# A three-layer decoder on one Trainium2 core: one block instead of three, with the next layer's first loads inside the last steps of the layer before

## The chip, the cores and the metric

The kernel runs on 1 core of one Trainium2 chip. Its time is the device time of one execution, in microseconds (us). The core has five engines with a queue each: PE (TensorE, matrix products), DVE (VectorE), ACT (ScalarE), POOL (GpSimd) and SP (SyncE). In this kernel SP issues every DMA. The engines run by themselves and meet only at semaphores: an instruction that waits holds back all that stands behind it in its own queue.

## The reference, cut to what matters

Sixteen sequences of 256 rows by 512 pass through three layers, each of which ends in a residual sum and a layer norm.

```python
# shapes: x (16, 256, 512), ctx_512 (16, 256, 256)
# layer 1: gated delta rule, 4 heads, chunks of 64
h = silu(conv4(x)); q, k = l2norm(h @ Wq), l2norm(h @ Wk); v = h @ Wv; beta = sigmoid(h @ Wb)
for chunk: A = tril(kb @ kc.T, -1); U = solve(eye + A, v*beta - kb @ S)
           o = q @ S + tril(q @ k.T) @ U;  S = S + k.T @ U
x1 = layernorm(x + (rmsnorm(o) * norm_w * silu(h @ Wg)) @ Wo)
# layer 2: cross attention over ctx_512, 16 heads of 32
q = x1 @ Wq + bq; k, v = ctx @ Wk + bk, ctx @ Wv + bv
x2 = layernorm(x1 + softmax(q @ k.T / sqrt(32)) @ v @ Wo + bo)
# layer 3: feed-forward, 2048 wide, with fp8 (4 exponent, 3 mantissa bits) operands in the second product
out = layernorm(x2 + fp8(relu(x2 @ w1.T + b1)) @ fp8(w2).T + b2)
```

Products of layers 1 and 2, and the first of layer 3, are computed as three matrix products: each operand is split into a high part (`_hi`, made by ACT as a rounded copy) and a low part (`_lo`, the rest, subtracted by DVE or POOL), and hi*hi + hi*lo + lo*hi is summed (`three_pass`, lines 92 to 94). So each weight is loaded by DMA into a staging buffer, copied to its high part by ACT (`weight_high`, `w1_high`) and subtracted to its low part by DVE (`weight_low`, `w1_low`) before its first use.

## The kernel before

`decoder` (line 2101) calls `delta_layer`, `cross_layer` and `ffn_layer`. Each has its own buffers, semaphores and its own `nc.Block()`. At the end of a block every engine comes to a barrier, and SP reaches it only when the last stores of the layer have landed (lines 349 and 350 for layer 1). Only then does the next block begin, so all buffers of the next layer can lie where those of the last one lay.

Between layers the data go through HBM: `x1_scratch` and `x2_scratch`, sixteen slices each. A layer reads a slice at its start and stores one at the end of each step.

Inside a layer the work is software-pipelined by batch. `step(b, par, ahead, ...)` does the main part of batch `b`, the projections of `b + 2`, the attention maxima or the gram products of `b + 1`, and (in layer 1) the end of `b - 1`. `ahead` says how many batches still follow; in the last step it is 0, and the step has much less in it. The order in each queue is the order in which the code is written. `after(eng, signal, b)` waits until `signal` has been raised for batch `b`, and `Signal.open` raises each signal by two batches at the start.

The start of layer 2 before: SP issues the loads of the first input `c_xr`, the identity, the weights of K, Q, V and O in five pieces, the contexts `c_cx` and some small vectors (lines 1302 to 1316). PE transposes `c_xr` (L1351), projects keys, queries and values of batches 0 and 1. The keys and queries, split in high and low parts, are then spread over partitions by 24 DMAs from SBUF to SBUF per batch (`stack_keys` L1281, `stack_queries` L1288), into `c_kst` and `c_qst`. ACT's `high` (L1546) for the queries of batch 1 waits until the stacked queries of batch 0 have landed, since it overwrites the buffer they come from. PE then computes the bias product `c_bv_rows` (L1474), which needs a PSUM bank that ACT frees after that.

The start of layer 3 before: SP loads `f_xr`, the identity, eight pieces of w1 of 512 KB (`f_stage`), small vectors, and eight pieces of w2. PE transposes `f_xr` in two halves (L1912); ACT and DVE split each half (L1972, L2018), DVE's subtraction of the first half frees the banks for the second, and after the second PE starts the first product (L92 to L94 on `f_w`).

## Time and profile before

| what | value |
|---|---|
| median of 3 runs | 1840.36 us (1838.08 to 1842.65) |
| the profiled execution | 1837.18 us, of which the span of the profile is 1835.4 us |
| PE busy | 1699.9 us (93%) |
| weight loads on PE | 1326.0 us (72%) |
| DVE busy | 1105.1 us (60%) |
| ACT busy | 646.6 us (35%) |
| POOL busy | 409.9 us (22%) |
| mean granted clock of PE | 0.97 of full speed |

The page cuts the span into 40 slices of 46 us. PE's busy share is 0.9 or more in most, and lower in the first, in the slices around 650 to 700 us and in those around 1300 to 1340 us. These are the two places where one layer ends and the next begins. In the row of the granted clock the same slices stand out.

Times in the rows are us from the start of the span. In an order-of-time row the first number is the start, the second the length, and the bracket gives the idle time of the engine before it and what ended it. A granted clock of 1.00 is 2.4 GHz and 0.50 is 1.2 GHz.

### The profile page before, as it was taken

To read this page: it belongs to the slowest core of one execution; us is meant where nothing else is said; L and a number is where in the kernel's file an instruction comes from. 1 tells how busy PE (TensorE), PEld (TensorE's weight loads), DVE (VectorE), ACT (ScalarE), POOL (GpSimd) and SP (SyncE) were. 2 spreads that over 40 slices of the span, in tenths; PEclk is the share of its full clock that TensorE was granted. 3 is DMA by queue.
4 is the path that set the end of the run, shared out by engine and by line. 5 is a ranking of instruction groups with operands and counts; after the bars stand their busy time and mean duration, and the time that the engine had idled before them with its cause. 6 is when DMAs were issued, how large, how long until landed. Compare 5 with 4: busy or idle time off the path is not lost. (4 is left out here: it accounts for less than half of the span.)

```text
span 1835.4 us, 36093 instructions
## 1 busy us (share of the span) xinstructions
PE 1699.9 (93%) x12392; PEld 1326.0 (72%) x12392; DVE 1105.1 (60%) x2233; ACT 646.6 (35%) x1369; POOL 409.9 (22%) x650
## 2 busy tenths in 40 slices
PE   4699999999999976899999999999689999999998
PEld 4587787877787756677787778777466777777775
DVE  5677677877777634677777777777434323331333
ACT  4344454444544324344434443443231111111110
POOL 2243343443333322222212221222100000000000
PEclk8899999999999988899999999999789999999999
DMA  5012121121121107345354535453061011101100
GB/s 160 20 35 50 43 54 41 43 65 41 42 54 30 44 25 225 88 122 139 98 132 121 138 98 132 122 137 81 35 226 46 1 46 46 46 0 46 46 23 23
DMA packets 164442, 136.08 MB, mean 74 GB/s; under 512 B 64576, under 2 KB 134400, under 8 KB 164352
## 3 DMA queue, kind: packets, MB, share of 16 engines
q1 hardware_dynamic: 164352, 135.02, 27.0%
q8 instruction: 40, 0.66, 0.2%
q14 instruction: 50, 0.41, 0.1%
HBM read 56.78 MB, written 27.33 MB: 46 GB/s over the span
## 5 line engine op out<-in xcount | busy, mean ns | idle before, releaser
L2027 DVE TENSOR_SCALAR f_hq<-f_bank,f_b 128x512 fp8e4<-128x512 f32 x64 | 48.0, 751 | 279.5 <-PE f_bank L94 279.5
L92 PE MATMUL f_bank<-f_xt_hi,f_w 128*128 128x512 f32 x512 | 204.1, 399 | 1.7 <-DVE f_xt_lo L2018 1.7
L93 PE MATMUL f_bank<-f_xt_lo,f_w 128*128 128x512 f32 x512 | 203.7, 398 | 0.0
L94 PE MATMUL f_bank<-f_xt_hi,f_w 128*128 128x512 f32 x512 | 202.9, 396 | 0.0
L1645 DVE TENSOR_REDUCE c_mx<-c_bank 128x2 f32<-128x512 f32 x256 | 165.2, 686 | 35.1 <-PE c_bank L1395 35.1
L1981 ACT ACTIVATE f_hq<-f_bank,f_b 128x512 fp8e4<-128x512 f32 x64 | 44.0, 687 | 359.5 <-PE f_bank L94 359.5
L1560 ACT ACTIVATE c_pt<-c_bank 128x512 f32<-128x512 f32 x256 | 132.2, 614 | 90.2 <-PE c_bank L1412 90.2
L1660 DVE RECIPROCAL c_rec<-c_bank 128x256 f32<-128x256 f32 x64 | 112.5, 1758 | 54.1 <-PE c_bank L1428 52.4
L92 PEld LDWEIGHTS f_bank<-f_xt_hi,f_w 128*128 128x128 f32 x512 | 96.7, 189 | 26.5 <-issue 2.1
L2093 POOL TENSOR_SCALAR f_va<-f_mv 128x1 f32<-128x1 f32 x32 | 8.2, 258 | 476.6 <-DVE f_mv L2044 476.6
L1941 PE MATMUL f_bank<-f_w,f_hq 128*128 128x512 fp8e4 x512 | 113.0, 379 | 1.1 <-DVE f_w L2070 1.1
L93 PEld LDWEIGHTS f_bank<-f_xt_lo,f_w 128*128 128x128 f32 x512 | 96.7, 189 | 23.4
L94 PEld LDWEIGHTS f_bank<-f_xt_hi,f_w 128*128 128x128 f32 x512 | 96.6, 189 | 23.1
L1395 PE MATMUL c_bank<-c_kst,c_qst 96*128 96x256 f32 x512 | 97.6, 308 | 6.6 <-DVE c_mx L1645 4.3
L1412 PE MATMUL c_bank<-c_qst,c_kst 98*128 98x256 f32 x512 | 88.8, 305 | 4.3 <-DMA c_qst<-c_m_lo 3.9
L1941 PEld LDWEIGHTS f_bank<-f_w,f_hq 128*128 128x128 fp8e4 x512 | 50.0, 98 | 58.5 <-issue 1.6
L1412 PEld LDWEIGHTS c_bank<-c_qst,c_kst 98*128 98x128 f32 x512 | 69.4, 193 | 31.4 <-ACT c_pt L1560 24.6
L1395 PEld LDWEIGHTS c_bank<-c_kst,c_qst 96*128 96x128 f32 x512 | 76.2, 199 | 21.1 <-DVE c_mx L1645 18.7
L823 DVE SCALAR_TENSOR_TENSOR d_acc<-d_xt,d_taps,d_acc 128x256 f32<-128x256 f32 x192 | 84.1, 503 | 6.9 <-ACT d_acc L641 6.9
L94 PE MATMUL c_bank<-c_xt_hi,c_w_q 128*128 128x256 f32 x256 | 72.4, 283 | 0.0
L93 PE MATMUL c_bank<-c_xt_lo,c_w_q 128*128 128x256 f32 x256 | 72.4, 283 | 0.0
L92 PE MATMUL c_bank<-c_xt_hi,c_w_q 128*128 128x256 f32 x256 | 72.4, 283 | 0.0
(222 smaller groups left out, 4165.3 us busy)
## 6 DMA issues: line engine op xcount, KB each, us to landing
c_kst<-c_k_hi SPq DMA_DIRECT2D x128, 128.0 KB, 2.3
c_qst<-c_q_hi SPq DMA_DIRECT2D x128, 128.0 KB, 3.4
d_xt<-in_xt SPq DMA_DIRECT2D x16, 518.0 KB, 3.7
d_xn<-in_x SPq DMA_DIRECT2D x16, 512.0 KB, 3.9
x_scratch<-d_x SPq DMA_DIRECT2D x16, 512.0 KB, 3.7
c_xr<-x_scratch SPq DMA_DIRECT2D x16, 512.0 KB, 5.4
c_kst<-c_k_lo SPq DMA_DIRECT2D x64, 128.0 KB, 2.3
c_qst<-c_q_lo SPq DMA_DIRECT2D x64, 128.0 KB, 3.3
```

The lines of the kernel that those rows point to most:

```text
L92: pe.matmul(out, lhi, rhi, start=first, stop=False)
L93: pe.matmul(out, lhi, rlo, start=False, stop=False)
L94: return pe.matmul(out, llo, rhi, start=False, stop=last)
L823: dve.scalar_tensor_tensor(acc[:, k, :], xt[par][:, k, t:t + L], taps[:, k, t:t + 1], acc[:, k, :], ALU.mult, ALU.add).then_inc(conv.sem, 1)
L1395: last = pe.matmul(bank[2 + h % 2][:, c * L:(c + 1) * L], qst[par][0:STACK, h, c * P:(c + 1) * P], kst[par][0:STACK, h, :], start=True, st ...
L1412: last = pe.matmul(bank[h % GH][:, c * L:(c + 1) * L], kst[par][0:FULL, h, c * P:(c + 1) * P], qst[par][0:FULL, h, :], start=True, stop=True)
L1560: act.activation(pt[:, h % SLOTS, :], bank[h % GH][:, :], ACT.Exp, scale=SCALE).then_inc(exps.sem, 1)
L1645: dve.tensor_reduce(mx[:, :, h:h + 1].rearrange("p c o -> p (c o)"), bank[2 + h % 2][:, :].rearrange("p (c n) -> p c n", c=NC), AX.X, ALU. ...
L1660: dve.reciprocal(rec[:, :], bk_[:, L:2 * L]).then_inc(recs.sem, 1)
L1941: last = pe.matmul(bank[4 + n % 2][:, :], hq[:, m, n * P:(n + 1) * P], w2[:, m, :], start=m == 0, stop=m == MT - 1)
L1981: act.activation(hq[:, m, :], bank[m % 4][:, :], ACT.Relu, bias=b1[:, m:m + 1], saturate=False).then_inc(hq_s.sem, 1)
L2027: dve.tensor_scalar(hq[:, m, :], bank[m % 4][:, :], b1[:, m:m + 1], 0.0, ALU.add, ALU.max, saturate=False)\
```

## The change

The three blocks become one. Each layer function now returns its five engine programs, the signals to open, the signals that the next layer must watch (`ends`) and a second, short set of programs called `early`. `decoder` writes for each engine the three layers' programs one after the other; in a late step of layers 1 and 2 each engine calls `following`, the next layer's `early` program. There is no barrier between layers; in its place stand waits on single signals of the layer before. All semaphores live for the whole kernel, and all are opened at the very start.

The buffers of layers 2 and 3 are laid out anew, so that what is loaded early lies on buffers of the previous layer that are no longer used. To save room the staging buffer of a weight now lies where its low part is written afterwards (`in_place`; in layer 3 `f_stage` lies on `w1[1]`), so DVE's subtraction reads and writes the same place. The number and shape of the matrix products do not change.

```diff
-        block = ctx.enter_context(nc.Block())
-        @block.sync
-        def _(sp):
+        def sync(sp, following):                       # layer 1
...
                 if ahead:
                     blocks_back(plus(b, 1))
+                if ahead == 1:
+                    following(sp)
                 if behind:
                     store(plus(b, -1), 1 - par)
...
                 copy_u(b, 1, u[:, 0, :], bank[4][:, :])
+                if not ahead:
+                    following(act)
                 copy_u(b, 4, u[:, 1, :], bank[4][:, :])
...
                 rest_of_v(b, par)
+                if not ahead:
+                    following(dve)
...
                 place_32(b)
+                if not ahead:
+                    following(pool)
...
+        def early_sync(sp):                            # of layer 2
+            after(sp, before["conv"], LAST)
+            load_weight(sp, 0)
+            after(sp, before["h_los"], LAST)
+            sp.dma_start(cx[0][:, :, :], io["ctxt"][0]...).then_inc(cx_in[0], 16)
+            after(sp, before["proj_k"], LAST)
+            load_weight(sp, 1)
+            after(sp, before["norms"], LAST)
+            sp.dma_start(ident[:, :], io["ident"]).then_inc(ident_in, 16)
+            after(sp, before["proj_v"], (B // 2 - 1, 0))
+            for i in range(2):
+                sp.wait_ge(before["x1_out"][i], 32)
+                sp.dma_start(xr[i][:, :, :], io["x1"][i]...).then_inc(xr_in[i], 16)
+            sp.dma_start(cx[1][:, :, :], io["ctxt"][1]...).then_inc(cx_in[1], 16)
+            ...                                        # bk, bq
+            after(sp, before["proj_v"], LAST)
+            load_weight(sp, 2)
+        def early_scalar(act):
+            weight_high(act, 0)
+            weight_high(act, 1)
+            after(act, before["proj_v"], LAST)
+            context_high(act, (0, 0), 0)
+        def early_vector(dve):
+            weight_low(dve, 0)
+            weight_low(dve, 1)
+        def early_gpsimd(pool):
+            after(pool, before["proj_v"], LAST)
+            context_low(pool, (0, 0), 0)
...
+            for i in range(2):                         # layer 2, SP, after layer 1's last store
+                sp.wait_ge(before["x1_out"][i], 16 * (B // 2 + 1))
+            load_weight(sp, 3)
+            load_weight(sp, 4)
             sp.dma_start(consts[:, :], io["consts"]).then_inc(late_in, 16)
...
+        def early_sync(sp):                            # of layer 3, called in layer 2's last step
+            ...                                        # waits on layer 2's products and stacks
+            sp.dma_start(ident[:, :], io["ident"]).then_inc(ident_in, 16)
+            ...                                        # consts, b1
+            for i, n in enumerate(w1_piece):           # all eight pieces of w1
+                sp.dma_start(stage[:, :, n], io["w1t"][:, n]...).then_inc(w1_in[i], 16)
+                if i == 1:                             # and x2 of batches 0 and 1
+                    ...
+        def early_scalar(act):
+            w1_high(act, 0)
+            w1_high(act, 1)
+        def early_vector(dve):
+            w1_low(dve, 0)
+            w1_low(dve, 1)
...
+    with ExitStack() as keep:
+        delta = delta_layer(nc, io, keep)
+        cross = cross_layer(nc, io, keep, delta.ends)
+        ffn = ffn_layer(nc, io, keep, cross.ends)
+        block = keep.enter_context(nc.Block())
```

What this does to the order of instructions, at three places. First SP's queue of DMAs where layer 1 ends. Before, from the last block of small transfers of layer 1 (`d_xc`) over its last three stores (`x_scratch<-d_x`) and the barrier:

```order
L317 DMA d_xc<-inv_scratch 128x8x16 [waits d_inv_out]
L321 DMA x_scratch<-d_x 128x2x512 [waits d_x1] x3
L100 UNCONDITIONAL_BRANCH [waits d_x1_out1,d_x1_out0]
L1259 UNCONDITIONAL_BRANCH [waits barrier_Pool_Activation_PE_DVE_SP_release]
L1302 DMA c_xr<-x_scratch 128x2x512
L1303 DMA c_ident<-in_ident 128x128
L1263 DMA c_pt<-in_w_k 128x2x512
L1305 DMA c_cx<-in_ctxt 128x2x256
L1263 DMA c_pt<-in_w_q 128x4x512
L1307 DMA c_bk<-in_bk 128x4
L1308 DMA c_bq<-in_bq 128x4
L1263 DMA c_x<-in_w_v 128x2x512
```

And in the changed kernel, from the row behind `d_xc` on:

```order
L1282 DMA c_st_w_k<-in_w_k 128x2x512 [waits d_conv]
L1288 DMA c_cx<-in_ctxt 128x2x256 [waits d_h_los]
L1282 DMA c_st_w_q<-in_w_q 128x4x512 [waits d_proj_k]
L1292 DMA c_ident<-in_ident 128x128 [waits d_norms]
L1296 DMA c_xr<-x_scratch 128x2x512 [waits d_x1_out0,d_proj_v]
L1296 DMA c_xr<-x_scratch 128x2x512 [waits d_x1_out1]
L1297 DMA c_cx<-in_ctxt 128x2x256
L1298 DMA c_bk<-in_bk 128x4
L1299 DMA c_bq<-in_bq 128x4
L1282 DMA c_st_w_v<-in_w_v 128x2x512 [waits d_proj_v]
L330 DMA x_scratch<-d_x 128x2x512 [waits d_x1] x3
L1282 DMA c_pt<-in_w_o 128x2x512 [waits d_x1_out0,d_x1_out1]
```

Ten loads of layer 2 have moved ahead of the last three stores of layer 1 (those of batches 13 to 15), the barrier and its branches are gone, and the first load behind the stores (a half of the O weight) waits for both store semaphores. Behind it, not shown, come the other half, consts, bv, bo and ones as before, and then the stacking of keys (`c_kst`).

Second, DVE in the last step of layer 1, from the state copy `d_s` to the gate. Before:

```order
L895 TENSOR_TENSOR d_s<-d_bank,d_own_head 128x512 [waits d_tail]
L928 TENSOR_TENSOR d_x<-d_bank,d_xn 128x512 [waits d_x1_out0,d_xn_in0,d_wo]
L930 BN_STATS d_stats<-d_x 128x6 [waits d_y]
L933 BN_AGGR d_mv<-d_stats 128x2 [waits d_y]
L901 TENSOR_TENSOR d_v<-d_v,d_bank 128x512 [waits d_vc,d_tail]
L905 TENSOR_REDUCE d_om<-d_att 128x4 [waits d_osqs]
L928 TENSOR_TENSOR d_x<-d_bank,d_xn 128x512 [waits d_wo]
L930 BN_STATS d_stats<-d_x 128x6 [waits d_y]
L933 BN_AGGR d_mv<-d_stats 128x2 [waits d_y]
L911 TENSOR_TENSOR d_att<-d_bank,d_sgw 128x512 [waits d_om,d_sgs,d_osqs]
```

Changed:

```order
L899 TENSOR_TENSOR d_s<-d_bank,d_own_head 128x512 [waits d_tail]
L932 TENSOR_TENSOR d_x<-d_bank,d_xn 128x512 [waits d_x1_out0,d_xn_in0,d_wo]
L934 BN_STATS d_stats<-d_x 128x6 [waits d_y]
L937 BN_AGGR d_mv<-d_stats 128x2 [waits d_y]
L905 TENSOR_TENSOR d_v<-d_v,d_bank 128x512 [waits d_vc,d_tail]
L1322 TENSOR_TENSOR c_w_k<-c_st_w_k,c_w_k 128x1024 [waits c_w_his]
L1322 TENSOR_TENSOR c_w_q<-c_st_w_q,c_w_q 128x2048 [waits c_w_his]
L909 TENSOR_REDUCE d_om<-d_att 128x4 [waits d_osqs]
L932 TENSOR_TENSOR d_x<-d_bank,d_xn 128x512 [waits d_wo]
L934 BN_STATS d_stats<-d_x 128x6 [waits d_y]
L937 BN_AGGR d_mv<-d_stats 128x2 [waits d_y]
L915 TENSOR_TENSOR d_att<-d_bank,d_sgw 128x512 [waits d_om,d_sgs,d_osqs]
```

The low parts of the K and Q weights of layer 2 have moved between the correction of `d_v` and the sum of squares `d_om` of layer 1's last batch.

Third, DVE where layer 2 ends, from the last product of the attention (`c_o`) over the residual sums (`c_x`) on. Before:

```order
L1663 TENSOR_TENSOR c_o<-c_bank,c_rec 128x256 [waits c_o_los,c_recs]
L1668 TENSOR_TENSOR c_x<-c_bank,c_x 128x512 [waits c_x_bo,c_wo_mm]
L1670 BN_STATS c_stats<-c_x 128x6 [waits c_y]
L1673 BN_AGGR c_mv<-c_stats 128x2 [waits c_y]
L1668 TENSOR_TENSOR c_x<-c_bank,c_x 128x512 [waits c_x_bo,c_wo_mm]
L1670 BN_STATS c_stats<-c_x 128x6 [waits c_y]
L1673 BN_AGGR c_mv<-c_stats 128x2 [waits c_y]
L1677 TENSOR_SCALAR c_x<-c_x,c_mv,c_rs 128x512 [waits c_rss] x2
L1139 UNCONDITIONAL_BRANCH
L2008 UNCONDITIONAL_BRANCH [waits barrier_Pool_Activation_PE_DVE_SP_release]
L2053 TENSOR_TENSOR f_w<-f_stage,f_w 128x4x256 [waits f_w_his]
L2018 TENSOR_TENSOR f_xt_lo<-f_bank,f_xt_hi 128x2x256 [waits f_xt_his,f_up_mm]
```

Changed:

```order
L1712 TENSOR_TENSOR c_o<-c_bank,c_rec 128x256 [waits c_o_los,c_recs]
L1942 TENSOR_TENSOR f_w<-f_stage,f_w 128x4x256 [waits f_w_his] x2
L1717 TENSOR_TENSOR c_x<-c_bank,c_x 128x512 [waits c_x_bo,c_wo_mm]
L1719 BN_STATS c_stats<-c_x 128x6 [waits c_y]
L1722 BN_AGGR c_mv<-c_stats 128x2 [waits c_y]
L1717 TENSOR_TENSOR c_x<-c_bank,c_x 128x512 [waits c_x_bo,c_wo_mm]
L1719 BN_STATS c_stats<-c_x 128x6 [waits c_y]
L1722 BN_AGGR c_mv<-c_stats 128x2 [waits c_y]
L1726 TENSOR_SCALAR c_x<-c_x,c_mv,c_rs 128x512 [waits c_rss] x2
L2081 TENSOR_TENSOR f_xt_lo<-f_bank,f_xt_hi 128x2x256 [waits f_xt_his,f_up_mm]
```

Two of the eight low parts of w1 have moved ahead of layer 2's last residual sums; the transposed input's low part now stands right behind the last norm.

## Rows read from the trace of the kernel before

**Rows 1.** By stretch: us, busy us of PE PEld DVE ACT POOL, clock, DMA share, GB/s

```profile
1330.00:1335.00 5.00, 0.00 (x0) 0.00 (x0) 0.00 (x0) 0.00 (x0) 0.00 (x0) 0.50 0.95 336
```

**Rows 2.** In order of time, PE, first boundary: start us, us, line, operation

```profile
685.35 0.40 PE L94 MATMUL d_bank<-d_w_o,d_at_lo 128*128 128x512 f32 x1
...
696.44 1.97 PE L1351 MATMUL c_bank<-c_ident,c_xr 128*128 128x128 f32 x8 [10.70 <-DMA c_ident<-in_ident]
...
707.11 0.28 PE L92 MATMUL c_bank<-c_xt_hi,c_w_q 128*128 128x256 f32 x1
```

**Rows 3.** In order of time, the DMA queue of SP, first boundary

```profile
692.70 0.38 SPq L1302 DMA_DIRECT2D c_xr<-x_scratch  x1
...
698.53 0.89 SPq L1263 DMA_DIRECT2D c_pt<-in_w_o  x1
...
702.27 0.53 SPq L1316 DMA_DIRECT2D c_ones<-in_ones  x1
...
709.08 0.74 SPq L1281 DMA_DIRECT2D c_kst<-c_k_hi  x1
```

**Rows 4.** DMA issues, 636 to 760 us: count, KB each, median us to landing

```profile
x_scratch<-d_x SPq DMA_DIRECT2D x3, 512.0 KB, 2.8
```

**Rows 5.** In order of time, ACT, first boundary

```profile
668.58 0.60 ACT L717 ACTIVATE d_u<-d_bank 128x512 f32<-128x512 f32 x1 [5.86 <-PE d_bank L512]
...
699.20 1.06 ACT L1571 ACTIVATE c_w_k<-c_pt 128x1024 fp32r<-128x1024 f32 x1 [5.35 <-DMA c_pt<-in_w_k]
...
702.51 1.91 ACT L1571 ACTIVATE c_w_q<-c_pt 128x2048 fp32r<-128x2048 f32 x1 [0.76 <-DMA c_pt<-in_w_q]
...
727.87 1.57 ACT L1546 ACTIVATE c_q_hi<-c_bank,c_bq 128x256 fp32r<-128x256 f32 x4 [5.43 <-DMA c_qst<-c_q_lo]
```

**Rows 6.** In order of time, DVE, first boundary

```profile
666.64 0.69 DVE L901 TENSOR_TENSOR d_v<-d_v,d_bank 128x512 f32<-128x512 f32 x1
...
670.10 0.69 DVE L905 TENSOR_REDUCE d_om<-d_att 128x4 f32<-128x512 f32 x1 [2.77 <-ACT d_att L722]
...
688.73 0.55 DVE L937 TENSOR_SCALAR d_x<-d_x,d_mv,d_rs 128x512 f32<-128x512 f32 x1 [0.77 <-POOL d_rs L1031]
```

**Rows 7.** DVE and POOL operations with two inputs in SBUF, alone and together

```profile
14.95 2.35 POOL L1036 TENSOR_TENSOR d_h_lo<-d_acc,d_h_hi 128x1024 fp32r<-128x1024 f32 x1 [10.69 <-DMA d_normw<-in_norm_w]
...
15.75 3.70 DVE L952 TENSOR_TENSOR d_w_v<-d_v,d_w_v 128x2048 fp32r<-128x2048 f32 x1 [1.73 <-ACT d_w_v L734]
...
700.29 1.23 DVE L1683 TENSOR_TENSOR c_w_k<-c_pt,c_w_k 128x1024 fp32r<-128x1024 f32 x1 [11.01 <-ACT c_w_k L1571]
...
704.45 2.29 DVE L1683 TENSOR_TENSOR c_w_q<-c_pt,c_w_q 128x2048 fp32r<-128x2048 f32 x1 [1.74 <-ACT c_w_q L1571]
...
717.08 1.27 POOL L1743 TENSOR_TENSOR c_cx_lo<-c_cx,c_cx_hi 128x512 fp32r<-128x512 f32 x1 [7.29 <-ACT c_cx_hi L1527]
```

**Rows 8.** In order of time, PE, where the bias product starts

```profile
730.39 1.88 PE L1474 MATMUL c_bank<-c_pt,c_bv_rows 128*128 128x512 f32 x4
```

**Rows 9.** In order of time, ACT, PE and DVE, second boundary

```profile
1312.60 0.42 ACT L1566 ACTIVATE c_o_hi<-c_o 128x256 fp32r<-128x256 f32 x1 [1.91 <-DVE c_o L1663]
...
1320.72 0.40 PE L94 MATMUL c_bank<-c_w_o,c_o_lo 128*128 128x512 f32 x1
...
1324.10 0.55 DVE L1677 TENSOR_SCALAR c_x<-c_x,c_mv,c_rs 128x512 f32<-128x512 f32 x1 [0.77 <-POOL c_rs L1765]
...
1338.67 1.28 DVE L2018 TENSOR_TENSOR f_xt_lo<-f_bank,f_xt_hi 128x512 fp32r<-128x512 f32 x2
...
1343.10 0.79 PE L92 MATMUL f_bank<-f_xt_hi,f_w 128*128 128x512 f32 x1 [1.66 <-DVE f_xt_lo L2018]
```

**Rows 10.** By stretch again: where the granted clock falls and comes back

```profile
1323.00:1324.00 1.00, 0.00 (x0) 0.00 (x0) 0.34 (x1) 0.00 (x0) 0.79 (x2) 0.90 0.00 0
...
1347.00:1348.00 1.00, 1.00 (x4) 0.77 (x4) 1.00 (x2) 0.82 (x1) 0.00 (x0) 0.65 1.06 377
```

**Rows 11.** DMA issues, 1325 to 1360 us: count, KB each, median us to landing

```profile
f_stage<-in_w1t SPq DMA_DIRECT2D x8, 512.0 KB, 8.9
```

More of the change, by code:

```diff
@@ L3 @@
 from contextlib import ExitStack
+from dataclasses import dataclass
 F32 = mybir.dt.float32
@@ L31 @@
 NORM_FLOOR = 1e-24
+@dataclass
+class Layer:
+    engines: dict
+    opens: dict
+    early: dict
+    ends: dict
+LAST = (B // 2 - 1, 1)
 class Signal:
@@ L350, in _, with tensor @@
                 sp.wait_ge(x1_out[par], 16 * (B // 2 + 1))
-        @block.tensor
-        def _(pe):
-            for x in (proj_k, proj_v, tr, gp, merge_mm, tail, at_tr, wo_s):
-                x.open(pe)
+        def tensor(pe, following):
             def product(out, h, w, c, tiles):
@@ L809, in _, with vector @@
                 att_high((B // 2 - 1, 1), c)
-        @block.vector
-        def _(dve):
-            for x in (conv, norms, kqn, pts, subst, blocks, s_s, w1d, om_s, gated, at_los, y_s, x1_s):
-                x.open(dve)
+        def vector(dve, following):
             def convolve(b, par, t):
@@ new lines, in context_high, with weight_high @@
+        def context_high(act, b, par):
+            landed(act, cx_in, b, par)
+            after(act, v_mm, b, back=1)
+            act.activation(cx_hi[:, :, :], cx[par][:, :, :], ACT.Copy).then_inc(cx_his.sem, 1)
+        def weight_high(act, i):
+            w, _, kt, st = pieces[i]
+            act.wait_ge(w_in[i], 16)
+            act.activation(w[0][:, :, :], st.rearrange("p (k n) -> p k n", k=kt), ACT.Copy).then_inc(w_his, 1)
+        def early_scalar(act):
[3 more added lines that the diff above has]
+            context_high(act, (0, 0), 0)
@@ L1516, in _, with scalar @@
             batch_pairs(pe, step)
-        @block.scalar
-        def _(act):
+        def scalar(act, following):
             act.preload_act_table_set("exp_and_others")
-            for x in (xt_his, k_his, q_his, cx_his, m_his, exps, o_his, vs):
-                x.open(act)
-            def context_high(b, par):
-                landed(act, cx_in, b, par)
-                after(act, v_mm, b, back=1)
-                act.activation(cx_hi[:, :, :], cx[par][:, :, :], ACT.Copy).then_inc(cx_his.sem, 1)
             def x_high(b):
@@ L1606, in step @@
                 out_high(b, GROUPS - 1)
+                if not ahead:
+                    following(act)
                 if ahead > 1:
@@ L1773, in _ @@
             pool.wait_ge(ones_set, 2)
-            context_low((0, 1), 1)
+            context_low(pool, (0, 1), 1)
+            for i in range(2):
+                pool.wait_ge(before["x1_out"][i], 16 * (B // 2 + 1))
             pool.wait_ge(late_in, 16 * LATE)
```

336 lines of the change are left out of this document (181 added, 155 removed).

## The prediction

> **What bounds the kernel now.** I read the page's 40 slices first: PE is busy 93% of the span and dips in three places, of which the start is not touched. The other two are the ends of layers 1 and 2. The view by stretch shows them: from 1330 to 1335 us no engine works, only DMA does, and the granted clock is 0.50 [rows 1]; at the first end PE waits 10.70 us [rows 2]. Between them PE sets the pace, and the change does not alter its products. So the sum is made at the two ends, by one question: which instruction of the new layer is the first that cannot start earlier, and by how much does it move? All behind it moves by the same amount.
>
> *First end.* PE ends layer 1 at 685.35 + 0.40 = 685.75, then stands idle until 696.44, and its queries start at 707.11 [rows 2]. DVE ends the last norm at 688.73 + 0.55 = 689.28 [rows 6], SP stores it, 2.8 us to landing [rows 4], and SP's first load of layer 2 starts at 692.70 [rows 3]. Then follow the loads, and at 709.08 the first stacking DMA [rows 3], as soon as the keys are split. The last of 24 stacked pieces of batch 0 releases ACT at 727.87 [rows 5], and PE starts the bias product at 730.39 [rows 8]. SP issues without a pause from 709.08 to that landing, so SP's queue, not PE, carries this start.
>
> *Second end.* PE's last product ends at 1320.72 + 0.40 = 1321.12, DVE's last norm at 1324.10 + 0.55 = 1324.65; layer 3's first big product starts at 1343.10 [rows 9].
>
> **The change, first end.** Removed: the barrier, and the loads between it and the first transpose. PE's transposes can follow its last output product at once, since input and identity are loaded 40 us earlier. The split of the K and Q weights and the first context is done in the last step.
>
> *What the last step pays.* ACT gets three copies, 1.06 + 1.91 for the weights and 0.60 for the context, 3.6 us together [rows 5]. It has 5.86 us idle ahead of 668.58 [rows 5]: hidden. SP issues the loads behind the return of `d_xc`, and the stores behind them have 20 us of room: hidden. DVE ends `d_v` at 666.64 + 0.69 = 667.3 and starts `d_om` at 670.10 after 2.77 us of idle time [rows 6]. Into that gap come low parts of 1.23 and 2.29 us [rows 7], 3.45 us when they run on without a gap: 0.65 us too long. POOL's `c_cx_lo`, 1.27 us alone [rows 7], starts when ACT is done, at about 668.58 - 5.86 + 3.6 = 666.3, and ends at 667.6; then DVE starts 0.3 us late.
>
> That two such operations hinder each other is seen in the trace: a subtraction of 2048 elements took DVE 3.70 us when it started beside POOL's `d_h_lo` (14.95 to 17.30) and 2.29 us alone [rows 7]. The Trainium skill ("SBUF — State Buffer", Who interferes with whom) says that a DVE instruction with two SBUF inputs and a GpSimd one that reads SBUF exclude each other for the whole instruction, whichever starts first; by that rule, with which this pair of rows agrees, the cost here would be the same 0.3 us, or none if DVE starts first.
>
> DVE is busy or waits for its own results from there to the last norm, so I let the whole 0.95 us pass on: last norm at 689.28 + 0.95 = 690.23. Bounds: 0 (the gap absorbs it) and, where the long subtraction is caught by POOL too, 0.95 + (3.70 - 2.29) = 2.4. I take 0.95, the case whose start times the rows give.
>
> *What bounds layer 2's start then.* Two chains. (a) PE: DVE takes the transposed input's low part right behind the norm, 1.28 us as in layer 3 [rows 9], so queries start at 690.23 + 1.28 = 691.5 instead of 707.11: 15.6 us earlier. (b) SP: it must wait for the landing of the last store, 690.23 + 2.8 = 693.0, then issue six loads, which before took from 698.53 to 702.27 + 0.53 = 4.27 us [rows 3], before the first stacking DMA. At that time DMA was crowded; at the 0.5 us of one issue (0.38 and 0.53 in rows 3) it would be 3.0 us. So stacking starts between 696.0 and 697.3; keys are split by about 693, so they no longer decide. I take the middle, 696.7: 709.08 - 696.7 = 12.4 us earlier. (b) is the later one, so it decides up to ACT's wait at 727.87. From there ACT needs 1.57 us for the queries' high parts and 0.60 for the value copy [rows 5], so the bias product could have started at 730.0, not 730.39: PE itself was 0.4 us late, and is no longer. First end: 12.4 + 0.4 = 12.8 us, bounds 10.3 (six loads as crowded as before, DVE 1.45 later still, no slack: 709.08 - 697.3 - 1.45) and 15.6 (chain a).
>
> **The change, second end.** The w1 loads (4 MB, and 1 MB of input) stand behind the store of batch 14, which goes out some 20 us before PE's last product; between 1330 and 1335 DMA moves 336 GB/s [rows 1], so 5 MB need 15 us and have landed before that product. ACT takes its two copies after 1312.60 + 0.42, 2.1 us, before it has other work; DVE its two subtractions, 2.4 us, before the residual sum, which needs the first twelve of PE's output products, and these begin after ACT's last copy and take over 4 us: both hidden. PE transposes the first half right behind 1321.12. DVE splits it after the last norm, from 1324.65, ending 1.28 us later at 1325.93 instead of 1338.67 + 1.28 = 1339.95. Before, the first big product came 1343.10 - 1339.95 = 3.15 us after that [rows 9]; so now at 1329.1, 14.0 us earlier. The 14 us hold where the clock is the same. Before, it fell 2.7 us after PE's last product (0.90 over 1323 to 1324) and came back at about 1347.7, 4.6 us after the product's start (0.65 over 1347 to 1348) [rows 10], which costs 2.3 us. Now PE has transposes at 1321 and 1325, and waits between them. I keep most of the loss and take 14.3; bounds 14.0 and 14.0 + 2.3 + 0.5 = 16.8 (full clock throughout, transposes in half of 1.97 us [rows 2]).
>
> **Elsewhere.** All signals opened at the start: ACT and DVE wait for the first DMA there anyway, and SP has no signal to open. Nothing is paid. Moved buffer addresses: no row shows a cost of an address; I take 0. The transfer volume is unchanged.
>
> **The sum.** 12.8 + 14.3 = 27.1 us. Against its own execution: 1837.18 - 27.1 = 1810.1 us. That execution lies 3.2 us under the median of the runs (1840.36) and below all three; against the median the same gain gives 1813.3. I forecast 1813, 1.5% faster; with the bounds of the terms and of the runs the likeliest case's own range is 1808 to 1818.
>
> **Rivals.**
>
> *A, more is freed.* SP's six loads go quickly and the wait for stores is short, so chain (a) decides: 15.6; and PE's clock stays up at the second end: 16.8. 32.4 in all, 1808.0. For it: the DMA rings are empty when SP issues. Against: the store's landing and six issues are serial and alone use up 5.8 us. 0.12.
>
> *B, the last step stretches.* DVE's 3.5 us stand ahead of a chain in which PE waits for DVE. If POOL also catches the long one, 1.4 us more; and if PE's longer idle time leaves its 24 output products at half clock (an estimate: 15 of them, 0.40 us long now [rows 2], 0.2 us longer each) 3.0 more. 4.4 in all: 1817.7. 0.14.
>
> *C, not what it says.* The early loads are issued, but SP or ACT stands behind one of the new waits until layer 1's stores, so the first end gives only the barrier and little more, about 3 us, and the second its 14.3: 1823. Against: the last signal waited for (`proj_v` of batch 15) is raised in the middle of the last step, and what it gates has the other half. 0.04.
>
> *D, instruction blocks come late; the slower side.* The instruction queues of the page's third part use the same 16 DMA engines. The last steps are straight code, now with MBs of early loads beside them. In the crowded stretch at layer 3's start a 512 KB load took a median of 8.9 us to land [rows 11]; an instruction block queued behind such loads would stop its engine for as long. 27.1 / 8.9 = 3.05: from the fourth stall on the critical path the kernel is slower, 1813.3 + 35.6 = 1849. One or two give 1822 to 1831. Against: in that very stretch (DMA share 0.95 [rows 1], 1.06 [rows 10]) PE, in straight code too, shows no unexplained idle time but 1.7 us that DVE ends [rows 9]. 0.03 for one or two, 0.03 for four.
> The Trainium skill ("Runtime: NRT & Kernel Launch", Instruction fetch mechanics) says that fetching is sequential and mostly hidden, and that a taken branch out of the window stalls; by that rule the removed branches at the barriers would be a small gain within the terms above, and D would not occur. No row here shows a stall by itself.
>
> **How the numbers follow.** Forecast 0.64, A 0.12, B 0.14, C 0.04, D 0.06. The range of 8 in 10 takes in the likeliest case with A and B: 1806 to 1820. What a measurement of this kernel can tell from no change is about 0.3%, 5.5 us. Slower: D's four stalls, 0.03. Within 0.3%: D with three stalls or an unseen cost of the new addresses, 0.01. Faster: the rest, 0.96.
>
> **What would show it.** In the changed profile: PE's idle time between the last output product of layer 1 and the first transpose of layer 2 is below 1 us; `d_om` of the last batch starts about 1 us later in relation to `d_v`; the first stacking DMA comes about 7 us after the last norm (19.8 before); ACT's wait for `c_qst` in batch 1 is longer than 5.4 us; layer 3's first big product comes 4.4 us after the last norm of layer 2 (18.4 before), at half clock. If stacking comes earlier than 5 us after the norm, (b) is mis-sized. If the steps between the ends differ from before in length, the new layout has a price and the reasoning is wrong there.

## The result

The changed kernel takes 1827.28 us (median of 6 runs, 1819.51 to 1831.00), the kernel before beside it 1840.46 (1838.08 to 1842.98). The ratio is 0.9925, with an interval of 0.9908 to 0.9941. It is faster, by 13.2 us where I forecast 27.1, and its runs spread over 11.5 us where those of before spread over 4.9. The profiled execution took 1824.52 us against 1837.18: 12.66 less, and this is the difference that is divided up here. Three marks cut both traces: SyncE's issues of `d_xc` (one per step of layer 1), its first and last issue of `c_m_hi` in layer 2, and layer 3's first big product.

Before, in order of time, the DMA queue of SP (start us, us, line, operation):

```profile
55.63 0.38 SPq L317 DMA_DIRECT2D d_xc<-inv_scratch  x1
...
640.86 0.38 SPq L317 DMA_DIRECT2D d_xc<-inv_scratch  x1
...
745.48 0.56 SPq L1293 DMA_DIRECT2D c_qst<-c_m_hi  x1
...
1293.69 0.57 SPq L1293 DMA_DIRECT2D c_qst<-c_m_hi  x1
```

The same marks after, and layer 3's first big product, to be held against 1343.10 in [rows 9]:

```profile
55.98 0.38 SPq L326 DMA_DIRECT2D d_xc<-inv_scratch  x1
...
650.05 0.38 SPq L326 DMA_DIRECT2D d_xc<-inv_scratch  x1
...
746.86 0.56 SPq L1367 DMA_DIRECT2D c_qst<-c_m_hi  x1
...
1294.46 0.56 SPq L1367 DMA_DIRECT2D c_qst<-c_m_hi  x1
...
1330.11 0.79 PE L104 MATMUL f_bank<-f_xt_hi,f_w 128*128 128x512 f32 x1 [1.65 <-DVE f_xt_lo L2081]
```

| stretch | before | after | difference | forecast |
|---|---|---|---|---|
| start to first `d_xc` | 55.63 | 55.98 | +0.35 | 0 |
| layer 1's fifteen steps (first to last `d_xc`) | 585.23 | 594.07 | **+8.84** | 0 |
| last `d_xc` to first `c_m_hi` (first end) | 104.62 | 96.81 | **-7.81** | -12.8 |
| layer 2's steps | 548.21 | 547.60 | -0.61 | 0 |
| last `c_m_hi` to first big product (second end) | 49.41 | 35.65 | -13.76 | -14.3 |
| from there to the end of the span | 492.26 | 492.59 | +0.33 | 0 |

The second end and the new addresses are as forecast. Two things are not: the first end gives 5.0 us less, and layer 1's steps, in which the change edits nothing, take 8.84 us more. By stretch (columns as in [rows 1]; behind each busy time stands the number of instructions), layer 1 before:

```profile
55.63:640.86 585.23, 562.34 (x4852) 458.98 (x4852) 436.85 (x1161) 275.89 (x646) 220.12 (x369) 0.99 0.18 44
```

and after:

```profile
55.98:650.05 594.07, 565.57 (x4852) 461.09 (x4852) 440.42 (x1160) 275.11 (x645) 220.80 (x369) 0.99 0.17 43
```

The same 4852 products, so it is not more work; PE is busy 3.2 us longer and idle 5.6 us longer. The mean clock of 0.99 hides a small part: in both kernels the granted clock is 0.50 for 6.8 us in the first of the fifteen steps, and after the change once more, for 3.4 us in the seventh (below).

**The first end, after.** POOL and DVE in order of time, then SP:

```profile
699.30 0.58 POOL L1034 TENSOR_TENSOR d_rs<-d_va,d_consts 128x1 f32<-128x1 f32 x1
699.91 3.88 DVE L941 TENSOR_SCALAR d_x<-d_x,d_mv,d_rs 128x512 f32<-128x512 f32 x1 [0.77 <-POOL d_rs L1034]
700.00 3.51 POOL L1804 MEMSET c_kst<- 32x4096 f32 x1
703.57 3.68 POOL L1806 MEMSET c_kst<- 32x4096 f32 x1
...
703.82 0.37 SPq L330 DMA_DIRECT2D x_scratch<-d_x  x1
706.81 0.89 SPq L1282 DMA_DIRECT2D c_pt<-in_w_o  x2
...
710.68 0.74 SPq L1355 DMA_DIRECT2D c_kst<-c_k_hi  x1
```

The last norm of layer 1, 0.55 us in [rows 6], takes 3.88 us. POOL's memset of `c_kst` waits only for `wo_s` and `rss` of the last batch; `rss` is also what the norm waits for, so POOL starts it 0.09 us after the norm, and the two end 0.28 us apart. Everything behind the last store is 3.33 us late. From the norm's end (703.79) to the first stacking DMA it is 6.89 us, as forecast (7; 19.8 before). Before, the same memset stood behind the barrier, beside another DVE operation. That one, a subtraction with two inputs in SBUF, did not stretch: it is the 2.29 us of [rows 7], which the prediction took to run alone:

```profile
702.70 3.51 POOL L1770 MEMSET c_kst<- 32x4096 f32 x1
```

**Inside layer 1, after.** PE and ACT in the seventh step:

```profile
303.36 0.65 PE L437 MATMUL d_bank<-d_x_wide,d_z1t 128*32 128x128 f32 x16
306.97 0.38 ACT L710 ACTIVATE d_d<-d_bank 128x256 f32<-128x256 f32 x1 [4.24 <-remote]
307.41 0.44 PE L429 MATMUL d_bank<-d_ident,d_d 128*128 128x128 f32 x2 [1.97 <-ACT d_d L710]
```

ACT's copy `d_d` waits for nothing but the product, issued by 304.01, and yet starts 3.0 us after it; PE then waits for the copy. (`remote` stands for a wait whose end the profile can put down to no instruction of this core.) In undisturbed steps the copy starts 0.34 us behind the start of the sixteenth of these matmuls. What a step has beyond that I call its surplus. Summed over the copies it is 9.5 us before and 13.0 after, so before has it too. The trace's semaphore records show in such steps that all engines' updates pause for 1 to 3 us, 8 to 12 us behind the `d_xc` issue (in this one from 303.84 to 306.22).

PE, which had worked for 1.14 of the 3.40 us up to the end of this wait, is then granted half the clock from 308.2 on. By stretch, after, and the same part of the seventh step before:

```profile
308.20:311.60 3.40, 3.40 (x40) 2.49 (x39) 1.19 (x4) 1.87 (x6) 2.02 (x6) 0.50 0.14 15
```

```profile
304.60:308.00 3.40, 3.40 (x76) 2.60 (x74) 1.49 (x4) 3.12 (x8) 2.21 (x7) 1.00 0.15 15
```

Forty products in the time of 76. An estimate from these rows is that 3.4 us at 0.50 cost half of themselves, 1.7 us.

### The profile page after: what moved, and what is told of

Same layout as the page of the kernel before. It is cut to its first block, busy times and chain, and to the rows that moved or that the text cites. A ratio compares the mean times of both kernels' runs of the same rounds, so it can differ in the third digit from the quotient of the medians.

```text
span 1822.7 us, 36081 instructions
## 1 busy us (share of the span) xinstructions
PE 1703.4 (93%) x12392; PEld 1327.3 (73%) x12392; DVE 1112.1 (61%) x2233; ACT 646.4 (35%) x1369; POOL 414.4 (23%) x650
## 4 chain that ended last, share of the span: by engine, by line
PE 63%; DVE 19%; issue 7%; DMA 5%; SPq 3%; ACT 1%; another core or an unknown queue 1%; DVEq 1%; POOL 0%; POOLq 0%; ACTq 0%
PE f_bank L104 7%; PE f_bank L105 7%; PE f_bank L106 7%; PE f_bank L2015 6%; PE c_bank L1494 5%; PE c_bank L1478 4%; PE c_bank L104 3%; PE c_bank L105 3%; PE c_bank L106 3%; DVE c_rec L1709 3%; DVE c_mx L1694 3%; PE d_bank L104 3%; PE d_bank L106 3%; PE d_bank L105 3%; SPq L315 2%
## 5 line engine op out<-in xcount | busy, mean ns | idle before, releaser
L1478 PEld LDWEIGHTS c_bank<-c_qst,c_kst 98*128 98x128 f32 x512 | 68.9, 192 | 32.8 <-ACT c_pt L1618 24.6
```

Of the source, the lines that this page charges most:

```text
L1478: last = pe.matmul(bank[h % GH][:, c * L:(c + 1) * L], kst[par][0:FULL, h, c * P:(c + 1) * P], qst[par][0:FULL, h, :], start=True, stop=True)
```

## Experiments

Ratios are to the kernel before, run beside each; it took 1838 to 1840 us, but 1848.5 beside the runs with VectorE's, ScalarE's or GpSimd's raises first and beside those of fillers 32 to 128. "Layer 1" is the sum of the fifteen steps in the one profiled execution, "half clock" the time in them at a granted clock of 0.50, without the first 6.8 us that all have.

| run | us | ratio | layer 1 | surplus | half clock |
|---|---|---|---|---|---|
| before, first profile | 1840.46 | 1 | 585.2 | 9.5 | 0 |
| changed, first profile | 1827.28 | 0.9925 | 594.1 | 13.0 | 3.4 |
| before, again | 1837.95 | 0.9998 | 586.7 | 11.0 | 0 |
| changed, again | 1823.04 | 0.9915 | 589.5 | 11.7 | 0 |
| changed, memsets after the norm | 1821.33 | 0.9907 | 592.9 | 12.5 | 0 |
| changed, all raises late | 1815.45 | 0.9870 | 586.8 | 10.3 | 0 |
| raises late and memsets late | **1812.30** | **0.9854** | 586.9 | 12.2 | 0 |
| raises late but TensorE's | 1817.21 | 0.9877 | 586.6 | 9.5 | 0 |
| only TensorE's late | 1822.92 | 0.9914 | 591.2 | 13.1 | 3.4 |
| before, filled | 1847.94 | 1.0051 | 589.7 | 14.2 | 0 |
| raises late but VectorE's | 1831.76 | 0.9917 | 605.1 | 16.3 | 17.1 |
| raises late but ScalarE's | 1824.90 | 0.9876 | 592.1 | 12.0 | 0 |
| raises late but GpSimd's | 1824.17 | 0.9873 | 591.5 | 16.7 | 0 |
| filler 32 | 1838.90 | 0.9945 | 608.3 | 19.7 | 17.1 |
| filler 64 | 1830.57 | 0.9892 | 602.5 | 23.8 | 17.1 |
| filler 96 | 1827.42 | 0.9889 | 594.7 | 22.6 | 10.2 |
| filler 128 | 1826.94 | 0.9882 | 592.4 | 17.7 | 3.4 |
| wide beta rows, no filler | 1809.50 | 0.9827 | 580.2 | 0.1 | 0 |
| wide beta rows, filler 32 | 1819.14 | 0.9881 | 588.9 | 0.0 | 3.4 |
| wide beta rows, changed kernel | 1811.82 | 0.9844 | 582.6 | 0.1 | 0 |

**Both kernels again.** No edit.

> The changed kernel unchanged, for its layer 1. Two theories of the 9.2 us by which layer 1's fifteen step lengths (first to last issue of d_xc by SyncE) summed to more in the profile after (594.1) than in the one before (585.2). (A) Layer 1 belongs to the program as laid out: it comes again at 591 to 597. (B) It is a draw of each execution: it may be anywhere from 585 to 597, and the time moves with it. The time: about 1827 either way, and the memset of c_kst beside the normalization's second half costs 3.3 again in both.

> The kernel before, unchanged, for the variation of its layer 1. (A) The fifteen steps of layer 1 sum to 584 to 587 again, time 1838 to 1843. (B) They vary from execution to execution as after's do: anywhere from 583 to 594.

Layer 1 took 589.5 us in the one and 586.7 in the other. A draw moves it by some us (594.1 and 589.5 for one kernel), so (B) is part of it, and 589.5 lies below the 591 that (A) asked for. But the pattern is the program's own: the seventh and ninth steps took 42.4 and 41.7 us in the first profile after and 41.0 and 39.6 here, against 39.4 and 39.5, then 38.6 and 39.9, before. The steps' lengths alone could not decide between (A) and (B); the next runs did.

**Memsets after the norm, and raises late.** The raises are the 41 semaphore increments by which the changed kernel opens the signals of layers 2 and 3 at its very start. The first run adds one wait, the second moves these raises:

```
             after(pool, before["rss"], LAST)
+            after(pool, before["x1_s"], LAST)
             pool.memset(kst[0][ROW_MAX:P, :, :].bitcast(F32), 1.0).then_inc(ones_set, 1)

-            for layer in layers:
-                for x in layer.opens.get(name, ()):
-                    x.open(eng)
...
+                    if layer is not None and opens_ahead(layer):
+                        opened(layer)
+                        layer.early.get(name, nothing)(eng)
```

Each engine now raises the signals of the next layer just ahead of its early part (TensorE at the start of the last step), and where it has none, at the layer's start.

> As the changed kernel, but GpSimd's two memsets of c_kst wait for the last normalization of layer 1 (one wait more on GpSimd). Theory: in the profile after, VectorE's second normalization took 3.88 us in place of 0.55 because the memset ran beside it, and the last store and all that follows SyncE's wait came 3.3 us later. Then this normalization takes 0.5 to 0.6 again, the first stacking DMA comes 3.3 us earlier relative to the last d_xc issue, and the time falls by 3.3: 1824. Rival: something else ends last there (context_low or the wait for the six loads), the time falls by under 1 us, and the memsets only move the stall to the next layer's DVE instructions (c_xt_lo, c_k_lo).

> As the changed kernel, but the semaphores of layers 2 and 3 are raised to their first values in the last step of the layer ahead (or at the layer's own start), not at the kernel's start: layer 1's program stands on each engine as many instructions from its start as in the kernel before (but for the branch into a block). (A1) If the raises, or the place of layer 1's instructions that they shift, cost the 9.2 us, layer 1's steps sum to 584 to 588 and the time falls to about 1818. (A2) If it is the one block itself or anything else, they sum to 591 to 597 and the time stays at 1827.

With the memsets late, in order of time, DVE, POOL and SP:

```profile
697.83 0.55 DVE L941 TENSOR_SCALAR d_x<-d_x,d_mv,d_rs 128x512 f32<-128x512 f32 x1 [0.77 <-POOL d_rs L1034]
698.41 0.37 SPq L330 DMA_DIRECT2D x_scratch<-d_x  x1
698.53 3.52 POOL L1805 MEMSET c_kst<- 32x4096 f32 x1 [0.73 <-DVE d_x L941]
...
705.52 0.74 SPq L1355 DMA_DIRECT2D c_kst<-c_k_hi  x1
```

The norm takes 0.55 us again, and nothing else took the stall over: from its end to the first stacking DMA 7.1 us. In all nine profiles that have the early memset without the added wait the norm takes 3.88. The time fell by 1.7 us only, inside this kernel's spread, and by 3 (ratio 0.9870 to 0.9854, intervals that overlap) where layer 1 is quiet. So the 3.3 us are read from the rows; the times alone do not prove them.

The late raises gave 7.6 us. Layer 1 is at 586.8, before's length, with before's step pattern. The theory (A1) holds; whether running the raises or displacing what stands behind them costs was open.

**Both together.**

> The late raises of semaphores (1815.45 alone, layer 1's steps 586.8) and the memsets of c_kst behind layer 1's last normalization, together. If the two losses are separate, the stretch from the last d_xc issue to the first c_m_hi issue shortens as it did with the memsets moved alone (94.4 to 93.9 in the batch's profiles, 96.8 in the first profile of the changed kernel, so 0.5 to 3) and the time is 1812.5 to 1815. Rival: the stretch is set by other things that vary, and the time stays at 1815.4.

1812.30 (1811.44 to 1812.52), 0.9854 with an interval of 0.9838 to 0.9869: 26.9 us below the 1839.19 of before on that chip, and faster than the changed kernel. The stretch from the last `d_xc` to the first `c_m_hi` is 91.79, 12.83 less than before. That this equals the 12.8 forecast is luck: the seven profiles with late memsets and late raises have 91.8 to 96.4 there (mean 94.6), the three with the old blocks 104.6, 108.5 and 105.9 (mean 106.3). By the means it is 11.8.

**Whose raises.**

> As the kernel with all raises late, but TensorE's twelve raises for layers 2 and 3 stand at its program's start. If the place of TensorE's instructions is what lengthens layer 1, its steps sum to 589 to 594 and the time is 1820 to 1825. If it is that of another engine's, they sum to 585 to 588 and the time is 1815.

> The complement: TensorE's raises late, those of ScalarE (10), VectorE (14) and GpSimd (5) at the start. If TensorE's place is what matters: layer 1's steps 585 to 588 and 1815. If that of one of these three: 589 to 594, 1820 to 1825, and the fetches of instructions fall, within a step, where they fell in the changed kernel (the long one 6 us behind the d_xc issue in steps of even number, where before and the late raises have it at 9).

> As the kernel with all raises late, but VectorE's fourteen raises stand at its program's start. Of the three engines that are left VectorE reads the most instructions per step (317 records in two steps, ScalarE 183, GpSimd 144), and fourteen of them are 3.4 us of its program, near the 3 us by which the long fetch moved ahead. If it is the one: layer 1's steps sum to 589 to 594, step 7 takes 40 to 42 us and the time is 1819 to 1824. If not: 585 to 588 and 1815.

> The same with ScalarE's ten raises at the start. If ScalarE is the one: layer 1's steps 589 to 594, 1819 to 1824. If not: 585 to 588 and 1815.

> The same with GpSimd's five raises at the start (five instructions are 2.7 us of its program, near the 3 us too). If GpSimd is the one: layer 1's steps 589 to 594, 1819 to 1824. If not: 585 to 588 and 1815. If none of the three alone lengthens layer 1, what counts is how the engines' fetches fall relative to each other.

TensorE's do nothing (0.9877, 586.6). The other three together bring everything back (0.9914, 591.2), and of the three VectorE's alone do (0.9917), ScalarE's and GpSimd's do not (0.9876 and 0.9873, as without). In the last three runs all of layer 1 is longer (592.1 and 591.5 in the two that should be at 586), so there the ratio decides and the absolute sums that I expected were wrong. VectorE's 605.1 and GpSimd's 591.5 have the same surplus, 16.3 and 16.7. What the first has more is 17.1 us at half clock, behind the late copies of its eighth to tenth steps; at half of that, an estimate, 8.5 of the 13.6 us are the clock. In the program with VectorE's raises first the one long instruction fetch of a loop pass stands 6 us behind the `d_xc` issue; with ScalarE's or GpSimd's it stays at 9, as before. (The expectations count steps from 0: their even ones are the fifth, seventh, ninth and eleventh here.)

**The kernel before, filled.** Idle increments at the start of layer 1's program:

```
+            for _ in range(12):        # 10 on ScalarE, 14 on VectorE, 5 on GpSimd
+                stand_alone(pe)
```

> The kernel before, with as many idle semaphore increments at the start of layer 1's program on each engine as the changed kernel has raises more there (TensorE 12, ScalarE 10, VectorE 14, GpSimd 5; on a semaphore that nobody waits for). If layer 1's lengthening comes from where its instructions stand, and neither from the one block nor from the last step: layer 1's steps sum to 589 to 594 with the changed kernel's pattern (steps 7 and 9 at 41 to 42 us), and the time is 1842 to 1848 where the kernel before has 1838. If it comes from the one block: 585 to 587 and 1838.

1847.94 against 1839.19, ratio 1.0051 (1.0035 to 1.0067), with the changed kernel's fetch places and long steps (40.8 and 40.9 us). Its profiled execution is its fastest (1843.39), so the 3.0 us that its layer 1 has over 586.7 are a low figure. Increments on which nobody waits are enough: it is the place of what stands behind them, not the raising. So the lengthening of layer 1 needs neither the one block nor the early loads nor the addresses.

**Fillers.** On the version with both repairs, idle increments at VectorE's start only.

> As the kernel with late raises and late memsets (1812.3, ratio 0.9854 to before), with 128 idle increments at VectorE's start. If the place within a fetched piece of 8 KB counts and an instruction is 64 bytes: layer 1's steps sum to 585 to 588 again, the long fetch stands 9 us behind the d_xc issue in steps of even number, and the ratio is 0.985 to 0.987 (up to 3 us lost at the start, where VectorE's first instruction may come later than 6.9 us). If more instructions ahead of the layer are what costs: 592 or more and a ratio of 0.990 or above.

> The same with 64, half a piece. By the place within a piece the fetches fall some 15 us earlier in a step than without filler (64 instructions at 0.24 us), among the products of the next layer half: unknown sign, layer 1's steps 583 to 594. By the number alone: 590 to 600.

> The same with 32, a quarter of a piece: by the place, the long fetch falls 8 us earlier in a step, about at the d_xc issue; layer 1's steps 583 to 594, sign unknown. By the number: worse than with 14, 592 to 597.

> The same with 96, three quarters. By the place: the long fetch falls 16 us later in a step than without filler; 583 to 594, sign unknown. By the number: between those of 64 and 128.

32 increments are the worst place (0.9945), and 128 bring the fetches back to where they stand without filler (8.8 to 9.2 us behind the issue in the fifth, seventh, ninth and eleventh steps) and a ratio of 0.9882, in which the first `d_xc` issue comes at 62.0 and not at 56.2, 5.8 us that the 128 themselves cost at the start; without them the ratio would be 0.985, as without filler (0.9854). So the place counts and not the number; that the same place comes round again at 128, one fetch of 8 KB, rests on this one value. The sums missed what I had expected: 128 has 592.4, which my words put on the side of the number (though the runs beside the 1848.5 are longer in layer 1 without filler too), and 32, 64 and 96 lie above their ranges. With 64 and 96 no fetch of 8 KB stands inside the loop at all, and layer 1 is not short: the surplus is at its largest. So the fetch is not all. What filler 32 adds in VectorE's own stream is seen in DVE's waits in layer 1, first the kernel before and the changed one (waited for: us in total, times, longest):

```profile
DVE d_kq L838 <- issue: 8.2, 4, 2.2
```

```profile
DVE d_kq L842 <- issue: 7.2, 4, 1.9
```

and with the filler of 32:

```profile
DVE d_neg_beta L837 <- issue: 7.9, 4, 2.2
DVE d_kq L846 <- issue: 7.8, 4, 2.1
```

Once per pass of the loop (two steps) DVE stands about 2 us and waits for nothing that the profile knows; the kernel before does so too, so this wait is not what the raises added. In all three traces an 8 KB packet of q14 starts within 0.5 us of each such wait's beginning. With the filler of 32 it happens twice, and the second place is on the path. With 64 and 96 this wait is gone altogether.

**The small packets.** The beta values of a batch go to DRAM in 1024 packets of 4 bytes. Written in rows of 32 bytes they are 128 (another head's beta then comes back):

```
-        beta_apart = io["beta"].rearrange("(g d) r -> (d r) g", d=NB)
+        beta_apart = io["beta"].rearrange("g (two r) -> (g two) r", two=2)
```

> As the kernel with late raises and late memsets (ratio 0.9854), but the beta values go to DRAM in rows of 32 bytes (128 packets) and not in 1024 packets of 4 bytes; the beta that comes back is therefore another head's, and the output another. Theory S (the small packets and TensorE's and VectorE's semaphore updates get in each other's way): ScalarE's copy d_d starts 0.34 us behind the last x_wide product in every step, as in undisturbed ones (in this kernel's own trace the surplus over that sums to 12.2 us), layer 1's steps sum to 572 to 580 and the ratio falls to 0.979 to 0.983. Theory D (the pause comes from something else in VectorE's or TensorE's stream): the surplus stays at 9 to 13, layer 1 at 585 to 590 and the ratio at 0.985.

> The same with the filler of 32 on VectorE, the worst place found (ratio 0.9945, layer 1's steps 608.3). Theory S: the place no longer matters and layer 1's steps come within 3 us of those of the run without filler. If the place costs by itself (a fetch that VectorE waits for: its part of the convolution stands 2 us later in a step there), 5 us or more remain. Theory D: 605 to 610 again.

> The changed kernel itself with the beta values in rows of 32 bytes. Theory S: layer 1's steps within 3 us of those of the first of these runs, and the ratio to before 0.981 to 0.984 (the memset's 3.3 us remain) where the changed kernel has 0.9915 to 0.9925. Theory D: layer 1's steps 589 to 594 and 0.991.

The page of the version with both repairs, and that with wide rows:

```profile
DMA packets 164442, 136.08 MB, mean 75 GB/s; under 512 B 64576, under 2 KB 134400, under 8 KB 164352
```

```profile
DMA packets 150106, 136.08 MB, mean 75 GB/s; under 512 B 50240, under 2 KB 120064, under 8 KB 150016
```

14336 packets fewer, 896 in each of 16 batches. ACT's waits ahead of `d_d` in layer 1, changed kernel:

```profile
ACT d_d L710 <- PE d_bank L437: 18.1, 11, 2.7
...
ACT d_d L710 <- remote: 14.7, 4, 4.2
```

with wide rows, and in order of time its seventh step:

```profile
ACT d_d L712 <- PE d_bank L437: 19.8, 15, 1.3
```

```profile
300.05 0.64 PE L437 MATMUL d_bank<-d_x_wide,d_z1t 128*32 128x128 f32 x16
300.76 0.38 ACT L712 ACTIVATE d_d<-d_bank 128x256 f32<-128x256 f32 x1 [1.34 <-PE d_bank L437]
```

32.8 us of waiting became 19.8, 1.3 us in every step; of the pauses of over 1 us (ten in the changed kernel) two are left, one of 2.1 us in the first of the fifteen steps and one of 1.3 us in the last, and the granted clock falls in no step but the first. The long fetch went too. DMA between 298 and 303 us, where such a fetch is the packet of q14, in the changed kernel:

```profile
q14 instruction: 1, 0.01, 3.6%
```

and with wide rows:

```profile
q14 instruction: 1, 0.01, 0.6%
```

3.6% of 16 engines' 5 us are 2.9 us, 0.6% are 0.5 us. So the long fetch was not the cause but a second victim of the same packets. Theory S holds for the pauses, and its number was too hopeful: layer 1 fell to 580.2, not below, and the ratio to 0.9827 (0.9807 to 0.9846), which by itself is not clear of 0.9854 (0.9838 to 0.9869). In the changed kernel the step is clear: 0.9915 (0.9900 to 0.9930) to 0.9844 (0.9827 to 0.9861).

The landings tell where the time goes. The 1024 packets are themselves moved within 2 us, 3 to 5 us behind the `d_xc` issue, but the transfer's sixteen semaphore increments come 7 to 13 us behind its own issue; with 128 packets they come 1 to 5 us behind it. The pauses lie between the packets and the last of these increments. The edit changes the number and the size of the packets together, so which of the two counts is not shown.

Of the place, two parts remain apart. With wide rows and filler 32 layer 1 is 8.7 us longer than without filler, with no surplus: this is VectorE's second `issue` wait (and one fall of the clock, 3.4 us long):

```profile
DVE d_neg_beta L837 <- issue: 7.9, 4, 2.0
DVE d_kq L846 <- issue: 7.5, 4, 1.9
```

In the changed kernel the place costs 2.4 us by itself (582.6 against 580.2, one profile each). Its time with wide rows, 1811.82, lies 2.3 us above that of the first wide run, less than the memset's 3.3: without the small packets the 7.6 us of the raises are not to be seen any more. Most of the raises' cost is thus not the place as such but how VectorE's shifted instructions meet the packets of the beta transfer.

For the first two profiles this gives an estimate of the 8.84 us: surplus 3.5 (13.0 less 9.5), half clock 1.7, place 2.4, together 7.6. The surplus alone is less than half of it.

## Why the prediction was wrong

- **The step that failed** is the sentence "All signals opened at the start: ACT and DVE wait for the first DMA there anyway ... Nothing is paid." It looked at where the 41 raises run and was right there (the first `d_xc` comes 0.35 us later). It left out that fourteen of them stand ahead of VectorE's whole program and move each instruction behind them within the pieces in which code is fetched. Measured: 7.6 us of the time (1823.04 to 1815.45), 8.8 on the kernel before when filled. This is not rival D, which expected fetches to be late behind the bulk loads of the last steps: the longest `issue` wait of PE at the first end is 4.33 us before and 4.42 after, so nothing was added there.
- **"I take 0" for the new addresses** was right: with the new addresses kept and the raises late layer 1 is at 586.8, and layers 2 and 3 are within 0.8 us of before. My last test, that longer steps would mean that "the new layout has a price", would have misled: longer steps they were, and the layout was not the cause.
- **First end: the term was mis-sized by one missing instruction.** From the last `d_xc` issue to the first stacking DMA it was 68.22 us before and 60.63 after, 7.6 less instead of 12.4. Of the 4.8 missing 3.33 are the last norm under POOL's memset. I had looked for DVE and POOL in each other's way only in the last step's subtractions, and counted the copies, the loads and the low parts that move, but not the two memsets, which move too. The page "SBUF — State Buffer" of the Trainium skill (Who interferes with whom) has the half of the rule that I passed over: `tensor_scalar` can use both ports, and then it and a GpSimd instruction exclude each other for the whole instruction. The row agrees: the norm ends 0.28 us after the memset. As to who waits, it is VectorE, though its record starts 0.09 us earlier. The other 1.5 us are the norm's start, 1.05 later than forecast (next point), and 0.4 from the norm to the stacking: the forecast's own times, 690.23 and 696.7, leave 6.5 us there where its text says about 7, and 6.89 were measured.
- **The last step (0.95 us forecast).** `d_om` starts 3.99 us behind `d_v`, 3.46 before: 0.53 later. The last norm's start relative to the last `d_xc` issue is 47.87 before, 49.87 after, 50.89 in the unchanged kernel's second profile and 48.33 with both repairs. Of the 2.0 us between the first two, 0.94 are there before the added work, at `d_v` (25.78 and 26.72 behind the issue): the granted clock is 0.50 for 6.8 us behind the last `d_xc` issue, for 3.4 before. Over the last output products it is 0.50 for 10.2 us, for 6.8 before. Other profiles of either kernel have these stretches the other way round, so this is the draw of an execution. The half clock over the output products, which rival B priced, is there in both kernels and so does not belong to the change; its 4.4 us did not come.
- **Chain (b) decides**, as said: store's landing 3.0 us, six loads 3.9 (4.27 and 3.0 were the bounds), then ACT's wait for `c_qst` 5.85 (above 5.43 in [rows 5]). PE's first transpose starts at 696.76, its last output product at 696.52: no idle time. Rival A is out, since stacking came 6.9 us after the norm.
- **Second end:** the product starts 4.33 us after the last norm's end (1325.23 + 0.55), forecast 4.4; 13.76 us of gain, forecast 14.3. As said, it runs at half clock:

```profile
1330.00:1331.00 1.00, 0.89 (x2) 0.80 (x3) 0.93 (x1) 1.00 (x3) 0.00 (x0) 0.50 0.62 139
...
1334.00:1335.00 1.00, 1.00 (x4) 0.71 (x4) 1.00 (x2) 0.77 (x1) 0.00 (x0) 0.50 1.07 408
1335.00:1336.00 1.00, 1.00 (x5) 0.81 (x4) 1.00 (x2) 0.29 (x1) 0.00 (x0) 0.71 1.00 385
```

- **The sum.** With the memset and the raises repaired the gain is 26.9 us (24.1 to 29.8 by the interval), forecast 27.1. The terms that were in the sum were about right, the second end by its rows and the first by the mean of its profiles; that they meet the forecast to 0.2 us is luck. The forecast for the kernel as it stood missed because two terms that were not in it had no bound.

Open: why a burst of small packets holds up semaphore updates, and why VectorE's place changes how often and for how long. With filler 96 DVE's `issue` waits are gone and only the surplus is long; that place together with fewer packets was not run.

## What to carry to other kernels

- An instruction that is added ahead of a long loop is paid where the code behind it comes to stand, not where it runs. If steps that were not edited change length, compare their pattern, put idle instructions in front of one engine at a time, and read the waits that end in `issue`.
- When work is moved ahead of an end, list for every engine what now follows its last wait, memsets too, and ask what runs beside the last operation on the path.
- A DMA of hundreds of 4-byte packets can cost engines that do not wait for it; look at what waits for semaphores between its issue and its landing.
- A late semaphore can cost more than its wait: read the granted clock just behind it, and not as the mean of a long stretch (0.99 in both kernels here).

## What was not expected of the hardware

- A memset of 32x4096 on POOL (3.51 us) stops a DVE `tensor_scalar` of 128x512 for its whole length: 3.88 for 0.55 us, in each of nine profiles. Beside the same memset a DVE subtraction of 128x2048 took its usual 2.29 us (before, 704.45).
- The effect of instructions ahead of VectorE's loop is gone again at 128, which would be 8 KB at 64 bytes each, an estimate (the packets of q14 are 8192 bytes, those of q8 16384). The Trainium skill's page "Runtime: NRT & Kernel Launch" (Instruction fetch mechanics) says that fetching is mostly hidden and that a taken branch out of the window stalls; the waits of about 2 us, once per loop pass, agree with the second half and are not hidden, and the size of a piece on q14 is half of the page's 16 KB.
- 1024 packets of 4 bytes per batch cost this layer 6.6 us (586.9 to 580.2) against 128 packets of 32 bytes: their landing comes 7 to 13 us behind the issue, and ahead of it ScalarE's copy of a finished product starts up to 4.4 us late. Behind such a late copy the granted clock was at times 0.50 for 3.4 or 6.8 us.
